# Two attention cores of a fused six-layer kernel: score blocks of one batch, sixteen to a step; the last projection with tokens on partitions

**Trace summary.** One profiled execution on the slowest core, in us unless ns is written; L12 is line 12 of the kernel. 1 busy time (PEld: TensorE's weight loads), 2 busy tenths in 40 slices (PEclk: granted clock), 3 DMA queues, 4 the chain that ended last, 5 costly groups with the idle time before them and its releaser, 6 DMA issues.

```text
span 2990.7 us, 38430 instructions
## 1 busy us (share of the span) xinstructions
PE 2738.2 (92%) x13180; PEld 1985.9 (66%) x13180; DVE 1313.4 (44%) x2566; ACT 1101.6 (37%) x2441; POOL 821.0 (27%) x610
## 2 busy tenths in 40 slices
PE   8999999997689999969799999999998999877696
PEld 5888888884467777738577777777775454335375
DVE  3333333336533333333264446446545163695133
ACT  3555555531311111131254554455444173324111
POOL 2444444420000000044514413431440521243101
PEclk9999999987789999979799999999999999999798
DMA  4222222232233444242111011001103300101232
GB/s 178 90 92 91 91 91 91 90 136 98 120 124 136 167 169 169 103 160 99 62 45 45 19 47 44 35 23 46 42 14 127 127 15 1 56 4 81 118 133 95
DMA packets 62432, 259.73 MB, mean 87 GB/s; under 512 B 7136, under 2 KB 15328, under 8 KB 56688
## 3 DMA queue, kind: packets, MB, share of 16 engines
q1 hardware_dynamic: 59760, 249.83, 22.3%
q0 software_dynamic: 2560, 8.39, 0.9%
HBM read 236.68 MB, written 29.38 MB: 89 GB/s over the span
## 4 chain that ended last, share of the span: by engine, by line
PE 60%; issue 21%; DVE 9%; POOL 7%; ACT 2%; DMA 1%; POOLq 0%; SPq 0%; DVEq 0%; ACTq 0%
PE PS L1635 10%; PE PS L1575 9%; PE PS L1576 8%; PE PS L1577 8%; PE PS L1591 5%; PE PS L1652 5%; POOL ARENA L621 2%; PE PS L1991 2%; DVE ARENA L1538 2%; POOL split L133 2%; POOL ARENA L623 2%; PE PS L2039 2%; DVE ARENA L1544 2%; PE PS L2048 2%; PE PS L1691 1%
## 5 line engine op out<-in xcount | busy, mean ns | idle before, releaser
L1575 PE MATMUL PS<-split 128*128 128x512 f32 (+5 forms) x1716 | 676.5, 394 | 26.3 <-POOL split L133 23.4
L1576 PE MATMUL PS<-split 128*128 128x512 f32 (+5 forms) x1716 | 660.0, 385 | 0.0
L1577 PE MATMUL PS<-split 128*128 128x512 f32 (+5 forms) x1716 | 659.5, 384 | 0.0
L133 POOL TENSOR_TENSOR split<-ARENA,split 128x512 fp32r<-128x512 f32 (+3 forms) x242 | 406.2, 1680 | 892.4 <-ACT split L888 481.7
L1635 PEld LDWEIGHTS PS<-ARENA 128*128 128x128 f32 x1680 | 318.2, 191 | 129.0 <-issue 97.8
L1575 PEld LDWEIGHTS PS<-split 128*128 128x128 f32 (+3 forms) x1716 | 320.6, 187 | 118.5 <-issue 36.6
L1635 PE MATMUL PS<-ARENA 128*128 x1680 | 393.5, 377 | 0.0
L1576 PEld LDWEIGHTS PS<-split 128*128 128x128 f32 (+3 forms) x1716 | 320.7, 187 | 69.7 <-issue 6.3
L1577 PEld LDWEIGHTS PS<-split 128*128 128x128 f32 (+3 forms) x1716 | 320.5, 187 | 67.8 <-issue 0.9
L710 ACT ACTIVATE XNT<-PS 128x128 f32<-128x128 f32 (+1 forms) x210 | 57.9, 276 | 521.3 <-PE PS L1635 521.3
L1652 PE MATMUL PS<-ARENA,XNT 128*128 (+1 forms) x420 | 214.9, 594 | 0.0
(11 more groups left out here) (288 smaller groups left out, 4030.6 us busy)
## 6 DMA issues: line engine op xcount, KB each, us to landing
ARENA<-in_m0w SPq DMA_DIRECT2D x88, 768.0 KB, 9.7
ARENA<-in_ctx SPq DMA_DIRECT2D x104, 512.0 KB, 3.5
ARENA<-in_m1w SPq DMA_DIRECT2D x24, 768.0 KB, 9.1
ARENA<-in_ctx SPq DMA_DIRECT2D x16, 1024.0 KB, 4.9
sorted_m<-in_zeros SPq DMA_DIRECT2D x2, 3840.0 KB, 24.5
ARENA<-in_ctx SPq DMA_DIRECT2D x8, 640.0 KB, 3.8
ARENA<-sorted_m SPq DMA_DIRECT2D x18, 256.0 KB, 4.5
result_m<-ARENA SPq DMA_DIRECT2D x18, 256.0 KB, 2.0
```

Of the source, the lines that this page charges most:

```text
L133: return eng.tensor_tensor(dst, src, hi.bitcast(F32), ALU.subtract)
L1575: M(out, a[0], b[0], start=start, stop=False)
L1576: M(out, a[0], b[1], start=False, stop=False)
L1577: return M(out, a[1], b[0], start=False, stop=stop)
```

**Timings so far.**

| what | us |
|---|---|
| time, median of 3 runs (2987.58 to 2997.6) | 2991.68 |
| the profiled execution, its own time | 2992.53 |
| span of its trace | 2990.7 |
| TensorE busy | 2738.2 (92%) |
| VectorE busy | 1313.4 (44%) |
| d core: first score matmul to first matmul of the output projection | 2404.24 to 2496.50 |
| e projection: its first matmul to the first score matmul | 2562.69 to 2704.53 |
| e core: first score matmul to first matmul of the output projection | 2704.53 to 2745.70 |

**Task.**

```python
# d: 32 query heads, 8 key heads, 64 wide; RMS norm over all heads; ALiBi bias, causal
xq = rms_norm(x @ wq.T, q_norm_w); xk = rms_norm(x @ wk.T, k_norm_w); xv = x @ wv.T
scores = einsum('bhtd,bhsd->bhts', xq, xk) / sqrt(64) + bias
out = einsum('bhts,bhsd->bhtd', softmax(scores), xv)      # then out @ wo.T

# e: 16 query heads, 4 key heads, 128 wide; RMS norm over each head, rotary embedding, causal
h = rmsnorm(hidden, attn_norm_w)
q = apply_rope(rmsnorm(h @ q_w.T, q_norm_w)); k = apply_rope(rmsnorm(h @ k_w.T, k_norm_w)); v = h @ v_w.T
attn = einsum('bhts,bhsd->bhtd', softmax(mask(q @ k.T / sqrt(128))), v)
hidden = hidden + attn @ o_w.T                            # then the last experts
```

**Change tried.** Scores are computed for one batch at a time: two heads by 64 queries (128 partitions) by the 64 keys of the same batch. A step holds sixteen such blocks, 1024 columns in two PSUM banks; d has 8 steps, e has 4. The bias or mask, the maximum, its subtraction, the exponential, the sum and the division each become one instruction over 1024 columns (sum and subtraction are VectorE's now; copies of heads are ScalarE's). TensorE's order is transposes of step i, scores of step i+2, weighted values of step i; the transposes are eight of 128 by 128, the weighted values eight matmuls with 64 keys and 256 columns. The projection of e has tokens on partitions: 24 chunks of 128 tokens by 512 features; the squares are summed along the free axis to 128 by 4 values, so the reciprocal is of four columns; rows are scaled, rotated, then transposed into the layout of the scores (four transposes and a ScalarE copy for each of the 20 query and key chunks), three chunks behind. The matmuls with ones are gone. The first load of the last experts' weights waits for the end of the rotary part. In the diff, most deleted lines are left out.

```diff
-        QT5 = area(0, 16, TOK)
+        QT5 = area(0, 8, B, 2 * SEQ)
...
-        ALIBI = area(20480, 8, 4, P)
+        OT5 = area(0, 8, TT, 2 * P)
+        ALIBI = area(20480, 2, 8, SEQ)
...
-        PB5 = XNT[:, :, :]
-        PT5 = XN[:, 0:2, :]
+        PB5 = [area(21504 + 1024 * n, 1024) for n in range(3)]
+        PT5 = [XN[:, 2 * n:2 * n + 2, :].rearrange("p a n -> p (a n)") for n in range(2)]
...
-        PT6 = area(41536, 2, 512)
+        PB6 = [area(20480, 1024), area(21504, 1024), XNT[:, 0:2, :].rearrange("p a n -> p (a n)")]
+        PT6 = [area(41536 + 1024 * n, 1024) for n in range(2)]
...
+        CHUNKS = [(t, c) for t in range(TT) for c in (4, 0, 1, 2, 3, 5)]
+        QK6 = [x for x in CHUNKS if x[1] < 5]
...
+            sp.wait_ge(S("e_rope"), 20)
             expert_weights("m1", 0)
...
+            def core(p):
+                for i in range(NSTEP[p]):
                     pool.wait_ge(S("core_rl"), SOFT[p] + i + 1)
+                    v = PBS[p][i % 3].rearrange("p (u n) -> p u n", u=16)
+                    pool.tensor_tensor(v, v, LSUM[i % 2].unsqueeze(2).to_broadcast([P, 16, SEQ]),
                                        ALU.mult).then_inc(S("core_pn"), 1)
 
+            core("d_")
+
+            for n, (t, c) in enumerate(QK6):
+                v = QN6[:, n % 2, :].rearrange("p (h n) -> p h n", h=4)
+                ra = RA6[:, n % 2, :].rearrange("p (h n) -> p h n", h=4)
+                rb = RB6[:, n % 2, :].rearrange("p (h n) -> p h n", h=4)
+                cos = COS6[:, c // 4, :].unsqueeze(1).to_broadcast([P, 4, P])
+                if n >= 2:
+                    pool.wait_ge(S("a_qt"), TT + 1 + n - 1)
+                pool.wait_ge(S("e_n"), n + 1)
+                chain(pool.tensor_tensor(ra, v, cos, ALU.mult))
+                pool.wait_ge(S("e_rb"), n + 1)
+                pool.tensor_tensor(ra, ra, rb, ALU.add).then_inc(S("e_rope"), 1)
...
+            def rows6():
+
+                def turned(n):
+                    t, c = QK6[n]
+                    act.wait_ge(S("a_qt"), TT + 1 + n + 1)
+                    if c == 4:
+                        ins = A(KT5[:, :, t * P:(t + 1) * P], PS[:, 6 + n % 2, :].rearrange("p (h n) -> p h n", h=4), ACT.Copy)
+                    else:
+                        for b in (0, 1):
+                            ins = A(QT5[:, 2 * c:2 * c + 2, 2 * t + b, :].rearrange("p k (h q) -> p k h q", h=2),
+                                    PS[:, 6 + n % 2, :].rearrange("p (k h n) -> p k h n", k=2, h=2)[:, :, :, SEQ * b:SEQ * b + SEQ],
+                                    ACT.Copy)
+                    ins.then_inc(S("a_qts"), 1)
+
+                n = 0
+                for u, (t, c) in enumerate(CHUNKS):
+                    if c == 5:
+                        act.wait_ge(S("proj_v"), TT + t + 1)
+                        A(V5[:, t, :], PS[:, u % 4, :], ACT.Copy).then_inc(S("values_out"), 1)
+                        continue
+                    act.wait_ge(S("proj_q"), 16 + n + 1)
+                    if n >= 2:
+                        act.wait_ge(S("sq_sum"), 2 + n - 1)
+                    A(SQ6[:, n % 2, :], PS[:, u % 4, :], ACT.Square).then_inc(S("proj_out"), 1)
+                    if n >= 3:
+                        turned(n - 3)
+                    act.wait_ge(S("sq_sum"), 2 + n + 1)
+                    A(r6[:, n % 2, :], ms6[:, n % 2, :], ACT.Sqrt, bias=eps6, scale=1.0 / 128).then_inc(S("sq_root"), 1)
+                    n += 1
+                for m in range(n - 3, n):
+                    turned(m)
...
+            def core(p):
+                n = NSTEP[p]
+
+                def exps(i):
+                    act.wait_ge(S("unit_summed"), CORE[p] + i + 1)
+                    A(PBS[p][i % 3], PBS[p][i % 3], ACT.Exp).then_inc(S("unit_activated"), 1)
+
+                def turned(i):
                     act.wait_ge(S("unit_used"), CORE[p] + i + 1)
+                    if i >= 2:
+                        act.wait_ge(S("core_pv"), SOFT[p] + NV[p] * (i - 1))
+                    A(PTS[p][i % 2], PSF[:, 2048:3072], ACT.Copy).then_inc(S("unit_evacuated"), 1)
+
+                def heads(i):
+                    for v in range(NV[p]):
+                        lo = head_banks(p, v)
+                        act.wait_ge(S("core_pv"), SOFT[p] + NV[p] * i + v + 1)
+                        for h in (0, 1):
+                            ins = A(head_rows(p, i, v)[:, :, h], PS[:, lo:lo + 2, :].rearrange("p b (k h q) -> p k h b q", k=4, h=2)[:, :, h],
+                                    ACT.Copy)
+                        ins.then_inc(S("core_oT"), 1)
+
                 for i in range(n):
+                    exps(i)
+                    if p == "d_" and i >= 2:
+                        heads(i - 2)
+                    if i >= 1:
+                        turned(i - 1)
+                    if p == "e_" and i >= 1:
+                        heads(i - 1)
+                if p == "d_":
+                    heads(n - 2)
+                turned(n - 1)
+                heads(n - 1)
+
+            core("d_")
 
 
             roots("en")
...
+            def core(p):
+
+                def totals(i):
                     dve.wait_ge(S("unit_activated"), CORE[p] + i + 1)
+                    if i >= 2:
+                        dve.wait_ge(S("core_pn"), SOFT[p] + i - 1)
+                    link(V.tensor_reduce(LSUM[i % 2], PBS[p][i % 3].rearrange("p (u n) -> p u n", u=16), AX.X, ALU.add))
+                    V.reciprocal(LSUM[i % 2], LSUM[i % 2]).then_inc(S("core_rl"), 1)
+
+                for i in range(NSTEP[p]):
+                    lo = 1024 * (i % 2)
+                    pb = PBS[p][i % 3]
                     dve.wait_ge(S("unit_projected"), CORE[p] + i + 1)
+                    if i >= 3:
+                        dve.wait_ge(S("unit_used"), CORE[p] + i - 2)
+                    if p == "d_":
+                        ins = V.tensor_tensor(pb.rearrange("p (u b n) -> p u b n", u=8, b=2),
+                                              PSF[:, lo:lo + 1024].rearrange("p (u b n) -> p u b n", u=8, b=2),
+                                              ALIBI[:, i % 2].unsqueeze(2).to_broadcast([P, 8, 2, SEQ]), ALU.add)
+                    else:
+                        ins = V.tensor_tensor(pb.rearrange("p (u n) -> p u n", u=16),
+                                              PSF[:, lo:lo + 1024].rearrange("p (u n) -> p u n", u=16),
+                                              mask6.unsqueeze(1).to_broadcast([P, 16, SEQ]), ALU.add)
                     ins.then_inc(S("unit_ready"), 1)
+                    if i >= 1:
+                        totals(i - 1)
+                    v = pb.rearrange("p (u n) -> p u n", u=16)
                     dve.wait_ge(S("unit_ready"), CORE[p] + i + 1)
...
+            def scaled(n):
+                t, c = QK6[n]
+                src = PS[:, CHUNKS.index((t, c)) % 4, :].rearrange("p (h n) -> p h n", h=4)
+                v = QN6[:, n % 2, :].rearrange("p (h n) -> p h n", h=4)
+                rb = RB6[:, n % 2, :].rearrange("p (h n) -> p h n", h=4)
+                dve.wait_ge(S("sq_root"), 2 + n + 1)
+                link(V.reciprocal(r6[:, n % 2, :], r6[:, n % 2, :]))
+                if n >= 2:
+                    dve.wait_ge(S("e_rope"), n - 1)
+                V.tensor_tensor(v, src, r6[:, n % 2, :].unsqueeze(2).to_broadcast([P, 4, P]), ALU.mult).then_inc(S("e_n"), 1)
+                dve.wait_ge(S("e_n"), n + 1)
                 for lo, hi in ((0, 64), (64, 0)):
+                    ins = V.tensor_tensor(rb[:, :, lo:lo + 64], v[:, :, hi:hi + 64],
+                                          SIN6[:, c // 4, lo:lo + 64].unsqueeze(1).to_broadcast([P, 4, 64]), ALU.mult)
                 ins.then_inc(S("e_rb"), 1)
 
+            for n in range(len(QK6)):
+                dve.wait_ge(S("proj_out"), 20 + n + 1)
+                V.tensor_reduce(ms6[:, n % 2, :], SQ6[:, n % 2, :].rearrange("p (h n) -> p h n", h=4), AX.X,
+                                ALU.add).then_inc(S("sq_sum"), 1)
+                if n >= 1:
+                    scaled(n - 1)
+            scaled(len(QK6) - 1)
+
+            core("e_")
...
+            def core(p):
+                n = NSTEP[p]
+
+                def score(i):
+                    if i >= 2:
+                        pe.wait_ge(S("unit_ready"), CORE[p] + i - 1)
+                    for m in (0, 1):
+                        for hp in (0, 1):
+                            for b in (0, 1):
+                                for h in (0, 1):
+                                    if p == "d_":
+                                        t, g = i // 2, 2 * (i % 2) + m
+                                        r, q, k = slice(64 * h, 64 * h + 64), 2 * g + hp, g
+                                        o = 256 * m + P * hp + SEQ * b
+                                    else:
+                                        t, g = i, 2 * h + m
+                                        r, q, k = slice(0, P), 2 * g + hp, g
```

(87 more changed lines are left out.)

**Effect.** Change in run time: -0.41%.

The changed kernel takes 2980.16 us (median of 6 runs, 2976.34 to 2985.02) against 2992.14 us before (6 runs): a ratio of 0.9959, 95% interval 0.9945 to 0.9973. That is 12 us faster; 42 were forecast, and 2980 lies above the range.

The account below looks back on a forecast made before the run. It took VectorE to bound the projection of e and TensorE the d core. From 2991.7 us it took 43 for the projection and added 1 for the cores: about 2950 us, between 2925 and 2975.

Parts of the forecast that it names:

- a chain of 20 VectorE rounds: Projection of e before the change: 141.8 us, 20 rounds of about 6.6 us, each with a 3.37 us reciprocal.
- rotary work: Projection of e: GpSimd needs about 2.1 to 3 us per chunk, so TensorE binds.
- The sum: New projection of e: 24 chunks 83 us, 80 transposes 11, fill and drain some 5; about 99 us, 43 less.
- VectorE's part of a chunk: New projection of e: VectorE keeps about 2.5 us per chunk, less than TensorE's share.
- 44 us for the e core: New e core: four steps with fill and drain make 44 us, against 41 before.
- the forecast's rival: Both cores: TensorE at about half the clock, some 80 us lost against 43 gained, about 3030 us; slower had chance 0.04.
- The loop of bias, sum, division, transposes and scores: Step of the new cores: near 10.5 us with hops; eight steps make some 90 us in d, against 92.

**Why the prediction was wrong.**

**The limit before was read rightly.** The forecast took the projection of the last attention (e) for a chain of 20 VectorE rounds with a 3.36 us reciprocal each, and put the gain there. With the new projection alone, between the old cores, the kernel took 2966.48 us against 2995.59: 29 us, the projection falling from 141.8 to 113.5 us.

**The projection was put 14 us too short, since its rotary work was taken as hidden.** The sum took 24 chunks and 80 transposes at TensorE's pace with 5 us to fill and drain, 99 us, and held that the rotary work is hidden behind it. It isn't: the transposes of a chunk come right after the matmuls two chunks on (the account of the change said three chunks behind; it is two). VectorE scales a chunk only after it has summed the squares of the next. So from the end of the next chunk's matmuls come its square (0.61 us), a sum and its wait, the scaling (0.70), two products (1.84) and GpSimd's addition (1.27), some 5.4 us, in which TensorE has only four transposes (0.44) and one chunk's matmuls (3.45) to do. TensorE waited 17.5 us in ten places. With the transposes one chunk later the wait fell to 3.6 us and the projection to 97.6 us: the price of 99 was right for a schedule that the kernel did not have.

VectorE's part of a chunk was also dearer than taken, 3.3 us (66.3 us for 20) against 2.5, though still below TensorE's. The two products took 0.97 us each in the mean (424 to 1491 ns) for 256 columns; in the round at 2658 us the long one ran while GpSimd multiplied the same tile. No run took GpSimd's work away, so that this is the reason is not shown. The group's row:

```profile
L1610 DVE TENSOR_TENSOR ARENA<-ARENA 128x256 f32<-128x256 f32 x40 | 37.0, 966 | 0.7
```

**The e core was put 17 us too short, since a halved clock was set aside; this is the main cause that the change gained 12 us, where the new projection alone gained 29.** The forecast had 44 us for the e core and named the halved clock as the way to lose, but set it aside, since the waiting stages before still had 0.89 and more in the mean. Those means were of stages in which the clock fell at the entrance and came back (in d 0.57 for the first 16 us, then 1.00); they said nothing of a core with a different mix of matmuls and waits. Nor were they the lowest of the kernel before:

```profile
800.00:840.00 40.00, 14.57 (x76) 12.50 (x75) 11.38 (x44) 5.26 (x8) 7.87 (x8) 0.58 0.90 346
...
2770.00:2830.00 60.00, 45.12 (x136) 26.96 (x135) 13.97 (x48) 10.79 (x27) 2.19 (x3) 0.78 0.27 110
```

The granted clock of the new e core was 0.50 for 43.7 of its 61.1 us, and 32 score records took 6.72 us. With extra matmuls of 512 columns in the waits of both cores, the clock went back to 1.00, the same records took 3.54 us, the e core 50.5 us, and the kernel 2957.18 us against 2995.59 although TensorE did more. The first 64 score records still ran at half the clock there; at 3.54 us for 32 they would have taken 6.8 us less, which by estimate leaves 44 us, the forecast's own figure for the e core. So the halved clock did come in both cores, as the forecast's rival had it. The rival's price of some 80 us was too high: filling the waits gave back 10.9 us in d and 10.6 in e.

A slow chain of hops at any clock is ruled out by this as the whole cause; with the old cores behind the new projection the e core took 41.1 us, so what stands ahead of it isn't the cause either. Nor are transfers: the d core stayed at 0.50 from 2430 to 2497 us with a DMA share of 0.00. These runs don't part the waits from the small score matmuls as what kept the clock down: in the e core TensorE ran its first 64 score records for 13.90 us without a gap, at 0.50. The Trainium skill, "TensorE: Matmul & The Clock Gate", section "HAM oscillation — how this bites in real kernels", describes short bursts of matmuls between waits for data, each of which starts at half the clock again. The d core, which waited 22.0 us in seven places at 0.50, is alike in its waits; the 13.90 us without a gap in the e core are not.

**The d core's step came out near the forecast by two errors that cancel.** The loop of bias, sum, division, transposes and scores was put at 10.5 us and took 10.3 (2464.09 to 2474.39). But the sum had the scores at 3.5 to 4.4 us at the full clock; they took 3.63 at half of it and 1.96 at the full one. So that the step was met is luck. With the waits filled, a round took 8.15 us (half of the 16.3 from 2427.58 to 2443.89) and the core 75.1 us. So d gained 6.3 us, and the clock kept some 11 from it.

**In sum:** 28.6 us from the projection and 6.3 from the d core, less 19.9 in the e core, are 15.0 us in the traces, 12.0 in the medians.

**What to carry to other kernels.**

When a change turns a steady stream of matmuls into long steps with waits, price TensorE's part at both clocks, stage by stage; a mean clock over a stage hides where it fell and whether it came back. A matmul that nobody needs, put into a wait, is a quick test of that, and here it paid for itself (22 us by the stages). In a software pipeline (here, transposes that follow some chunks behind the matmuls), count from the code how many chunks lie between a producer and its use and sum the whole chain of the other engines over that distance, also where each engine's busy time per chunk is below the limit.

**What the hardware showed unexpectedly.**

At the full clock, 32 score records of 64 columns took 1.96 us in d, where each product uses 64 of the rows and neighbours use opposite halves, but 3.54 us in e, where each uses all 128. Before, 8 records of 128 columns took 1.09 us in d and 0.89 in e:

```profile
2712.17 0.89 PE PS L2039 x8
```

In e, where only the columns were halved, a record stayed as it was (0.111 us each time). In d it fell to less than half (0.136 to 0.061 us); there the neighbours, which before used the same half of the rows, now use opposite ones as well, and no run parts the two.
